# A graph layer's edge work on VectorE: products as scalar-tensor-tensor, and its halves placed anew in a four-layer transformer

## What was changed

Six two-operand VectorE instructions (products, differences, a maximum and a sum, all with both inputs in SBUF) are written as scalar-tensor-tensor, with a multiplication of the first input by 1.0 in front. The table of halves is changed: in a layer's projections nine steps have one instead of eleven (seven instead of eight in the first layer), and in its FFN steps 4 and 10 have two.

```diff
         for i in range(NT):
-            take(("a", L, i), int(i in (1, 4, 6, 8, 11, 13, 15, 18, 20, 22, 24) and (L > 0 or i >= 8)))
+            take(("a", L, i), int(i in (2, 5, 8, 11, 13, 16, 19, 21, 24) and (L > 0 or i >= 8)))
...
         for i in range(NT):
-            take(("f", L, i), 1)
+            take(("f", L, i), 2 if i in (4, 10) else 1)
...
+            def combine(out, in0, in1, op):
+
+                return nc.vector.scalar_tensor_tensor(out=out, in0=in0, scalar=1.0, in1=in1, op0=ALU.mult, op1=op)
...
-                nc.vector.tensor_tensor(Q[:, k, :, :], Q[:, k, :, :], KV[:, k, :, 0:HID], ALU.mult).then_inc(e_prod, 1)
+                combine(Q[:, k, :, :], Q[:, k, :, :], KV[:, k, :, 0:HID], ALU.mult).then_inc(e_prod, 1)
...
-                n = mark(nc.vector.tensor_tensor(carried.rearrange("p (h w) -> p h w", h=HEADS),
+                n = mark(combine(carried.rearrange("p (h w) -> p h w", h=HEADS),
...
-                nc.vector.tensor_tensor(rows, rows, s40[:, :].unsqueeze(2).to_broadcast([P, G * HEADS, DH]), ALU.subtract).then_inc(qsub, 1)
+                combine(rows, rows, s40[:, :].unsqueeze(2).to_broadcast([P, G * HEADS, DH]), ALU.subtract).then_inc(qsub, 1)
...
-                nc.vector.tensor_tensor(rows, rows, qsum[:, :].unsqueeze(2).to_broadcast([P, G * HEADS, DH]), ALU.mult).then_inc(q_norm, 1)
+                combine(rows, rows, qsum[:, :].unsqueeze(2).to_broadcast([P, G * HEADS, DH]), ALU.mult).then_inc(q_norm, 1)
...
-                    return mark(nc.vector.tensor_tensor(kmx[:, :].rearrange("p (c f) -> p c f", c=C), kmx[:, :].rearrange("p (c f) -> p c f", c=C),
+                    return mark(combine(kmx[:, :].rearrange("p (c f) -> p c f", c=C), kmx[:, :].rearrange("p (c f) -> p c f", c=C),
                                                         keys_of[:, i, :, :], ALU.max))
...
-                            nc.vector.tensor_tensor(xm[:, i, :], xm[:, i, :], first_half[:, i, :], ALU.add).then_inc(x_added, 1)
+                            combine(xm[:, i, :], xm[:, i, :], first_half[:, i, :], ALU.add).then_inc(x_added, 1)
```

## The program it belongs to

```python
# graph branch: once
logits = einsum('ehd,ehd->eh', q[dst], k[src]) / sqrt(D)
expv = exp(logits - segment_max(logits, dst)[dst])
agg = segment_sum(expv / segment_sum(expv, dst)[dst] * v[src], dst)
# transformer branch: 4 layers
for i in range(4):
    h = layernorm(x)
    q = softmax(split(h @ Wq) * scale, axis=-1)
    k = softmax(split(h @ Wk) * scale, axis=-2)      # over all nodes: needs the largest key first
    v = split(h @ Wv)
    x = x + (q @ (k.T @ v)) @ Wo + bo
    h = layernorm(x)
    x = x + gelu(h @ W1 + b1) @ W2 + b2
```

## The kernel as it stood

| | before |
|---|---|
| median of 3 runs | 1833.39 us (1833.19 to 1833.77) |
| the profiled execution, its own time | 1828.56 us |
| its span | 1826.5 us |
| TensorE matmul busy | 1586.9 us (87%) |
| VectorE busy | 1251.6 us (69%) |
| ScalarE busy | 1044.7 us (57%) |
| GpSimd busy | 1174.5 us (64%) |
| mean granted TensorE clock | 0.937 |

### Profiler output for the unedited kernel

The page is one execution under the profiler, slowest core; times in us unless marked ns, Lnnn a source line. Parts: engine busy times, 40 slices in busy tenths (PEclk is TensorE's granted clock), DMA queues, the critical chain, the costliest instruction groups (busy, mean ns, idle before and its releaser), DMA issues. The chain is left out here.

```text
span 1826.5 us, 26244 instructions
## 1 busy us (share of the span) xinstructions
PE 1586.9 (87%) x8971; PEld 1300.4 (71%) x8971; DVE 1251.6 (69%) x2790; ACT 1044.7 (57%) x2782; POOL 1174.5 (64%) x882
## 2 busy tenths in 40 slices
PE   5989578999976799997956999978657999589999
PEld 3445368999744699995546999945557999478998
DVE  6337776877787678666976877679746865578623
ACT  2647436666664376665724776666336777259633
POOL 3418876878888768788887778888845877240000
PEclk9989888999997899998988999989878999799999
DMA  7666565556765655568557555685794555320002
GB/s 170 192 176 165 155 153 146 147 151 173 190 169 158 172 130 156 154 175 200 145 148 166 148 159 160 168 202 156 176 195 131 155 152 167 89 53 1 1 1 71
DMA packets 206237, 263.79 MB, mean 144 GB/s; under 512 B 119412, under 2 KB 151918, under 8 KB 206106
## 3 DMA queue, kind: packets, MB, share of 16 engines
q0 software_dynamic: 148128, 164.73, 36.7%
q1 hardware_dynamic: 56370, 95.84, 18.7%
q10 hardware_dynamic: 1608, 1.56, 0.3%
HBM read 190.42 MB, written 70.70 MB: 143 GB/s over the span
## 5 line engine op out<-in xcount | busy, mean ns | idle before, releaser
L519 POOL DMA_INDIRECT KV<-kv_tab,src_i x400 | 550.9, 1377 | 158.2 <-issue 120.0
L512 POOL DMA_INDIRECT QWB<-q_tab,dst_i x400 | 549.3, 1373 | 155.4 <-issue 117.3
L1346 PE MATMUL bank<-hT,w_big 128*128 128x125 f32 x4000 | 476.3, 278 | 0.0
L1346 PEld LDWEIGHTS bank<-hT,w_big 128*128 128x128 f32 x4000 | 466.3, 195 | 0.3
L1355 PE MATMUL bank<-w_down,hg 128*125 128x256 f32 x2000 | 454.1, 380 | 0.0
L1355 PEld LDWEIGHTS bank<-w_down,hg 128*125 128x125 f32 x2000 | 367.2, 188 | 50.8
L1101 ACT ACTIVATE hg<-bank,b_mix 128x125 f32<-128x125 f32 x800 | 226.2, 372 | 69.7 <-PE bank L1346 69.0
L1402 PE MATMUL bank<-w_qkv,hT 128*125 128x512 f32 x400 | 199.5, 623 | 0.0
L1090 ACT ACTIVATE hT<-bank,ln 128x125 f32<-128x125 f32 x200 | 90.1, 451 | 144.9 <-PE bank L1330 140.3
L710 DVE TENSOR_TENSOR QWB<-QWB,KV 125x1280 f32<-125x1280 f32 x80 | 118.8, 1485 | 76.1 <-DMA KV<-kv_tab,src_i 75.0
L754 DVE SCALAR_TENSOR_TENSOR S<-S,same 125x264 f32<-125x264 f32 x320 | 158.7, 496 | 11.3
(11 more groups left out here) (244 smaller groups left out, 2173.1 us busy)
## 6 DMA issues: line engine op xcount, KB each, us to landing
log<-S SPq DMA_DIRECT2D x80, 595.0 KB
QWB<-q_tab,dst_i POOLq DMA_INDIRECT x400, 4.6
KV<-kv_tab,src_i POOLq DMA_INDIRECT x400, 5.4
kv_tab<-kvs SPq DMA_DIRECT2D x5, 1137.5 KB
log<-S SPq DMA_DIRECT2D x80, 69.1 KB
w_big<-in_L_mix_W SPq DMA_DIRECT2D x4, 1024.0 KB, 10.1
w_down<-in_L_mix_W SPq DMA_DIRECT2D x4, 1024.0 KB, 19.2
xm<-in_x SPq DMA_DIRECT2D x5, 560.0 KB
```

The costliest lines, as they stand in the source:

```text
L512: gp.indirect_dma_start(out=Q[:, b % 2, t, :], out_offset=None, in_=q_tab, in_offset=bass.IndirectOffsetOnAxis(ap=dst_i[:, b * T + t:b * T ...
L519: gp.indirect_dma_start(out=KV[:, b % 2, t, :], out_offset=None, in_=kv_tab, in_offset=bass.IndirectOffsetOnAxis(ap=src_i[:, b * T + t:b * ...
L1346: ins = mm(psH(i, half)[:, k, :], w_big[:, c, (4 * half + k) * 128:(4 * half + k + 1) * 128], columns_in[:, c, :], start=(c == 0), stop=(c ...
```

## Expected

The prediction took TensorE to limit the FFN and full GpSimd gathers the projections. Its terms, 36 + 5 + 4 - 4 - 4 = 37 us, were cut to 34 us, giving 1799 us, range 1781 to 1822.

## On the chip

New time over old: 1.0044, so close to no change.

| | before | after |
|---|---|---|
| median of 12 runs | 1831.34 us (1822.33 to 1834.98) | 1837.41 us (1831.39 to 1845.95) |
| ratio of the times | | 1.0044, 95% interval 1.0025 to 1.0063 |
| span of the profiled execution | 1826.5 us | 1837.1 us |
| mean granted TensorE clock | 0.937 | 0.945 |

What follows compares the result with a forecast made beforehand.

Steps and rivals of the forecast that it cites:

- The doubled FFN steps: FFN: two steps ask VectorE for about 10.5 us in a tile of 8.9 us; charged 1 us a layer, 4 us.
- Projections: Projections: fewer halves and shorter gathers give 12 us for each of three layers and 5 us for the first.
- TensorE's wait for the last largest key: End of the projections: TensorE waits 11.30 us for VectorE there, and that wait lies on the path.
- shorter gathers: Projections: 45 gathers would take about 70 us at 1.55 us each, and VectorE's 5.3 us wait would go.
- The key softmax: Key softmax: a gain of 1 us a layer.
- Scalar-tensor-tensor letting the gathers pass: Projections: gathers that met a tensor-tensor product took 1.96 us, undisturbed ones 1.21 us; the new form might let them pass.
- Scalar-tensor-tensor 59 ns longer: Projections: 487 ns against 428 ns for tensor-tensor; some 14 such instructions a layer cost 1 us, 4 us in all.
- The way to a slower kernel: Doubled FFN steps each hold TensorE 5 us, gathers stay blocked, projections gain little; near 1841 us; slower given 0.08.

## Looking back

### Why the prediction was wrong

The main cause: GpSimd's gathers for the graph layer are one stream through all four layers that has hardly any room, and the change moves work within that stream and takes nothing from it. From its first gather to its last the stream took 1,413 us before, and 1,337 us of them were gathers and the steps between them. In the FFN both TensorE (207.2 of 208.1 us in layer 3) and GpSimd (about 201 us) were full. The change gave the FFN two more halves a layer, and the idle time in the stream grew from 76 to 92 us. The last gather ended at 1547.6 us before and at 1558.6 us after, 11.0 us later, and the span grew by 10.6 us. With a tenth more gathers, and nothing else changed, the kernel took 1921.3 us in one run, and its span was again the stream's end plus 277 us. With a fifth fewer it took 1757.5 us.

- **The doubled FFN steps, priced at 1 us a layer: this is the step that failed.** I weighed VectorE's room (165.6 of 222 us) and did not ask for GpSimd's. It had 130 gathers of 1.36 us with 0.3 us between them in those 222 us, about 215 us. A half takes it 8.35 us (five times 1.37 + 0.3), and TensorE's step is about 8.4 us up to the 15th and 7.4 us in most of the rest. So, as an estimate from these figures, 25 halves need 209 us and 27 need 225 us. The FFN of layers 1 to 3 took 209.9, 211.3 and 208.1 us before and 229.6, 224.4 and 227.6 us after, 17.4 us more in the mean. With a fifth of the gathers left out, the same table of halves cost 4.8 us a layer there. So about 12.6 us were the supply, if the two parts simply add, and 4.8 us two halves falling in one step. With an eleventh gather a batch and nothing doubled, the FFN took 226.5 to 231.0 us.
- **Projections, forecast to give 41 us: right in size, in part by luck.** They took 90.4, 90.6, 89.8 and 88.8 us before and 81.6, 82.4, 75.5 and 81.9 us after, 38.2 us less. GpSimd was full there, as read (its idle time in the stream was 0.7 us in all four layers' projections), and TensorE's wait for the last largest key, which the forecast put on the path, fell from 38.9 to 16.1 us over the four layers. But a part of the forecast gain was to come from shorter gathers, and they stayed as long as they were. The first layer gave 8.8 us, and 5 us were forecast; the other three gave 29.4 us, and 36 us were forecast.
- **The key softmax, forecast to give 4 us: nothing.** It took 217.1 us in the four layers before and 217.4 us after.
- **Savings of single stages were added up.** With the two halves taken out of the projections, nothing doubled in the FFN and six halves left for the end, layer 4 began 31 us earlier, and the kernel still took 1832.5 us against 1831.8 us: the last gather ended at 1557.7 us, 10 us later than in the kernel before. A gather of batch b + 2 waits until batch b's buffer is free. Where the table gives fewer halves than GpSimd can serve, GpSimd stands still. With the whole change its idle time in the projections of layers 2 and 4 went from 0 to 22 us. In layer 4's FFN it fell, from 38 to 24 us, as ScalarE's wait there for a store of sums fell from 25.7 to 12.4 us. The rest of the 16 us is spread over the other stages.
- **Scalar-tensor-tensor letting the gathers pass: wrong.** The mean gather into the query buffer took 1.373 us before and 1.379 us after; with the six instructions rewritten and the old table, 1.372 us. In the kernel after, a gather that began at 1052.33 us under a scalar-tensor-tensor that ran until 1053.25 us took 2.00 us and ended 1.08 us after it. In the kernel before, one that met a tensor-tensor ending at 866.80 us (the difference in the query softmax; the prediction calls it a product) ended 1.09 us after that. The Trainium skill ("SBUF — State Buffer", section "Who interferes with whom") says that a VectorE instruction with two SBUF inputs contends with a GpSimd instruction that reads SBUF. The traces agree, if a gather counts as one, as its indices lie in SBUF: under both forms, which have two inputs, the gather ended about 1.08 us after the instruction, and under a tensor-reduce, which has one, it took the undisturbed 1.21 us.
- **Scalar-tensor-tensor 59 ns longer: wrong here.** The carried sums took 428 ns as tensor-tensor and 430 ns in the new form, the largest key 424 and 423 ns. The 487 ns that I had gone by are of an instruction whose scalar is a column of a tile; the new ones have the constant 1.0. The count of 14 a layer was short too, as the largest key alone is 25. With the form alone, the time was 1.0010 of before (0.9996 to 1.0025).
- **The way to a slower kernel** named in the prediction (TensorE held for 5 us at each doubled step, gathers blocked as before, 1841 us) came near the measured time, and was given 8 in 100. Two of its parts were wrong: the projections gained 38 us and not little, and the two doubled steps by themselves cost 4.8 us a layer and not 10 us; the larger part of the loss is the supply of gathers, which it does not name.

### What to carry to other kernels

An engine that is 64% busy over the whole kernel can still bind it, if its work is one stream with a fixed start and a fixed remainder behind it: add its busy time and the steps between its instructions from the first to the last, and see what idle time is left. That idle time is the most that moving the stream's consumers between stages can win. A stage that then gets more of them has to be measured against the stream's rate (here 8.35 us a half), as well as against the room of the engine that does the work.

### What the runs showed of the hardware

- An indirect gather of 125 rows took GpSimd 1.21 us undisturbed, with 0.30 us to the next, whether its rows were 1 or 2 KB long. If it began under a VectorE instruction with two inputs in SBUF that ran for about 1.5 us, tensor-tensor or scalar-tensor-tensor alike, it mostly ended about 1.1 us after that instruction, and took up to 2.6 us. Gathers that began under a tensor-reduce took 1.21 us. The 800 gathers had a mean of 1.37 us, so this costs about 130 us of the stream, an estimate from the two means.
- With an immediate scalar, scalar-tensor-tensor cost the same as tensor-tensor (1,486 and 1,485 ns for 1280 columns). One with a scalar from a tile took about 60 ns more (487 against 428 ns for 264 columns); the two also differ in how their operands lie, so that it is the scalar is not shown.
- A short wait of TensorE was followed by a slower clock. After the 2.21 us wait at 1052 us, the granted clock was 0.68 over the next 5.4 us, a mix of the levels of 2.4 and 1.2 GHz, and the group of 16 matmuls took 5.30 us against 3.62 us. The window (A:B, length, busy PE, PEld, DVE, ACT, POOL, granted clock, DMA share, GB/s):

```profile
1052.60:1058.00 5.40, 5.40 (x20) 4.44 (x18) 5.29 (x10) 5.36 (x13) 4.79 (x3) 0.68 0.49 135
```
